# Plain fp32 products instead of split high and low parts in the tail of a two-layer cross-attention kernel

### What is the reference?

```python
# layer 0
xn, yn = layernorm(x, ln1_w, ln1_b), layernorm(ctx, ln2_w, ln2_b)
q = xn @ Wq; k, v = split(yn @ Wkv)
x = x + softmax(q @ k.T * hd**-0.5) @ v @ Wproj + bproj
x = x + gelu(layernorm(x, ln3_w, ln3_b) @ W1 + b1) @ W2 + b2
# layer 1
x = x + mha(h := layernorm(x, ln1), h)          # self attention over 1024 tokens
x = x + mha(layernorm(x, ln2), ctx)             # cross attention, 77 context rows
h = layernorm(x, ln3)
return x + gelu(h @ mlp_w1.T + b1) @ mlp_w2.T + b2
```

### What was edited?

In the tail, the factors of P1, of the queries, of the masked scores, of P2, and of the first hidden block's first product and the last block's second product of the MLP are kept in fp32 and multiplied by one plain fp32 matmul for each contraction tile. Their splits go; P1's and P2's products over the first 128 channels are issued ahead of the transposes of the second 128. The residual add is done for each token tile and alternates with its statistics. Weights SO, CQ and CO are copied by GpSimd instead of split. Several runs of `pe_warm` become shorter. Hidden blocks 1 to 7 of the first product and 0 to 6 of the second stay split.

```diff
+NSB = WB_SO
...
-        WH = sb("WH", [P, NWB, 512], F32R)
-        WL = sb("WL", [P, NWB, 512], F32R)
+        WH = sb("WH", [P, NSB, 512], F32R)
+        WL = sb("WL", [P, NSB, 512], F32R)
+        WF = sb("WF", [P, NWB - NSB, 512], F32)
...
-        KHL = sb("KHL", [P, 2, CT, L], F32R)
+        KF = sb("KF", [P, CT, L], F32)
+        KM = sb("KM", [P, CT, HPM, L], F32)
...
-        P1 = front(0, OT, 1, 0, xa=0)
-        A2 = front(0, OT, 0, 0, "l1_ln2_w", "l1_ln2_b", mi=0, urgent=True)
-        P2 = front(0, OT, 1, 0, xa=1)
-        M1 = front(0, OT, 0, 0, "l1_ln3_w", "l1_ln3_b", mi=1, urgent=True)
+        P1 = plain(0, OT, 0, xa=0)
+        A2 = plain(0, OT, 0, mi=0, norm=True)
+        P2 = plain(0, OT, 0, xa=1)
+        M1 = plain(0, OT, 0, mi=1, norm=True, split=True)
+        A2.w, A2.b, M1.w, M1.b, M1.slot = "l1_ln2_w", "l1_ln2_b", "l1_ln3_w", "l1_ln3_b", 0
...
+        def pe_plain_mm(f, blk, t, ct):
+            return nc.tensor.matmul(PS[:, 2 + t, 0:D], XF[:, ct, t * P:(t + 1) * P], wfull(blk, ct, 0, D),
+                                    start=(ct == 0), stop=(ct == CT - 1))
+        def pe_plain_first(pe, f, blk):
+            pe.wait_ge(*f["xfa"].at(1))
+            pe.wait_ge(*full["w_full"].at(blk - NSB + 1))
+            for t in range(OT):
+                pe_plain_mm(f, blk, t, 0)
+        def pe_plain_transposes(f):
+            for t in range(OT):
+                last = nc.tensor.transpose(PS[:, f.banks + 1 - t, t * P:(t + 1) * P], XA[:, f.xa, t, P:2 * P], identf[:])
+            last.then_inc(f["tr"].sem, 1)
+        def pe_plain_second(pe, f, blk):
+            for t in range(OT):
+                if t == 0:
+                    pe.wait_ge(*f["xfa"].at(2))
+                else:
+                    pe.wait_ge(*f["xfd"].at(1))
+                pe_plain_mm(f, blk, t, 1).then_inc(pj[id(f)]["pm"].sem, 1)
...
+        def pe_m1_plain(pe, F, n):
+            pe.wait_ge(*M1["xfa"].at(1))
+            pe.wait_ge(ld["mlp1"], 16)
+            for ct in range(CT):
+                if ct == 1:
+                    pe.wait_ge(*M1["xfd"].at(1))
+                last = nc.tensor.matmul(PS[:, 2, 0:n], w1_raw(ct, 0), XF[:, ct, 0:n], start=(ct == 0),
+                                        stop=(ct == CT - 1))
+            last.then_inc(F["m1"].sem, 1)
+        def pe_m2_plain(pe, F, i, tiles):
+            pe.wait_ge(*F["gelu"].at(i + 1))
+            for t in range(tiles):
+                last = nc.tensor.matmul(PS[:, 4 + t, 0:D], GF[:, i % 2, t * P:(t + 1) * P], w2_raw(i),
+                                        start=False, stop=True)
+            last.then_inc(F["m2"].sem, 1)
...
         def pe_group_q(pe, m):
-            pe.wait_ge(*A2["xl"].at(CT))
-            pe.wait_ge(*split["w_low"].at(WB_CQ + 1))
-            split_mm(PS[:, 4 + m, 0:OWN], [(wsq(WH, WB_CQ, ct, m * P, P), wsq(WL, WB_CQ, ct, m * P, P),
-                                            XTH[:, A2.slot, ct, 0:OWN], XTL[:, A2.slot, ct, 0:OWN])
-                                           for ct in range(CT)]).then_inc(q2["q_mm"].sem, 1)
+            pe.wait_ge(*A2["xfa"].at(1))
+            pe.wait_ge(*full["w_full"].at(WB_CQ - NSB + 1))
+            for ct in range(CT):
+                if ct == 1:
+                    pe.wait_ge(*A2["xfd"].at(1))
+                last = nc.tensor.matmul(PS[:, 4 + m, 0:OWN], wfull(WB_CQ, ct, m * P, P), XF[:, ct, 0:OWN],
+                                        start=(ct == 0), stop=(ct == CT - 1))
+            last.then_inc(q2["q_mm"].sem, 1)
         def pe_group_scores(pe, g):
             t, m = GROUPS[g]
-            pe.wait_ge(*q2["q_low"].at(m + 1))
-            pe.wait_ge(*km["k_mask"].at(2 * CT))
+            pe.wait_ge(*q2[f"q_bias{m}"].at(1))
+            pe.wait_ge(*km["k_mask"].at(CT))
             pe.wait_ge(*G2["g_shift"].at(g - 1))
-            cols = slice(t * P, (t + 1) * P)
             for b in range(2):
                 heads = slice(b * HPM // 2, (b + 1) * HPM // 2)
-                last = split_mm(PS[:, 2 * (g % 2) + b, 0:HPM // 2 * L],
-                                [(QHI[:, m, cols], QLO[:, m, cols],
-                                  KM[0][:, m, heads, :].rearrange("p h n -> p (h n)"),
-                                  KM[1][:, m, heads, :].rearrange("p h n -> p (h n)"))])
+                last = nc.tensor.matmul(PS[:, 2 * (g % 2) + b, 0:HPM // 2 * L], QF[:, m, t * P:(t + 1) * P],
+                                        KM[:, m, heads, :].rearrange("p h n -> p (h n)"), start=True, stop=True)
             last.then_inc(G2["g_smax"].sem, 1)
...
+        def act_plain(act, f, ct, n):
+            act.wait_ge(*f["tr"].at(ct + 1))
+            nc.scalar.copy(XF[:, ct, 0:n], PS[:, f.banks + ct, 0:n]).then_inc(f["xfa"].sem, 1)
+        def act_norm_plain(act, f):
+            act.wait_ge(*f["tr"].at(1))
+            nc.scalar.activation(XF[:, 0, 0:OWN], PS[:, f.banks, 0:OWN], ACT.Identity,
+                                 scale=col(f.w, 0), bias=col(f.b, 0)).then_inc(f["xfa"].sem, 1)
+        def act_high(act, f):
+            for ct, xf in ((0, "xfa"), (1, "xfd")):
+                act.wait_ge(*f[xf].at(1))
+                nc.scalar.copy(XTH[:, f.slot, ct, 0:OWN], XF[:, ct, 0:OWN]).then_inc(f["xh"].sem, 1)
...
+            if F is F1 and i == HB - 1:
+                return
...
+        def dve_plain(dve, f):
+            dve.wait_ge(*f["tr"].at(CT))
+            nc.vector.tensor_copy(XF[:, 1, P:OWN], PS[:, f.banks, P:OWN]).then_inc(f["xfd"].sem, 1)
+        def dve_norm_plain(dve, f):
+            dve.wait_ge(*f["tr"].at(CT))
+            nc.vector.tensor_scalar(XF[:, 1, 0:OWN], PS[:, f.banks + 1, 0:OWN], col(f.w, 1), col(f.b, 1),
+                                    ALU.mult, ALU.add).then_inc(f["xfd"].sem, 1)
+        def dve_low(dve, f):
+            for ct, xf in ((0, "xfa"), (1, "xfd")):
+                dve.wait_ge(*f[xf].at(1))
+                dve.wait_ge(*f["xh"].at(ct + 1))
+                nc.vector.tensor_tensor(XTL[:, f.slot, ct, 0:OWN], XF[:, ct, 0:OWN],
+                                        XTH[:, f.slot, ct, 0:OWN].bitcast(F32), ALU.subtract).then_inc(f["xl"].sem, 1)
...
+        def dve_plain_stats(dve, f, nxt, before):
             st = pj[id(f)]
             dve.wait_ge(*st["xb"].at(f.n))
-            for i in range(f.n // 2):
-                dve.wait_ge(*st["pm"].at(i + 1))
-                xs = X[:, f.t0 + 2 * i:f.t0 + 2 * i + 2, :].rearrange("p t c -> p (t c)")
-                nc.vector.tensor_tensor(xs, PS[:, bank + i, :], xs, ALU.add).then_inc(st["pev"].sem, 1)
+            dve.wait_ge(*before[0].at(before[1]))
+            for t in range(f.n):
+                dve.wait_ge(*st["pm"].at(t + 1))
+                nc.vector.tensor_tensor(X[:, t, :], PS[:, 2 + t, 0:D], X[:, t, :], ALU.add).then_inc(st["pev"].sem, 1)
+                dve.wait_ge(*st["pev"].at(t + 1))
+                nc.vector.bn_stats(bst[:, t, :], X[:, t, :]).then_inc(nxt["bn"].sem, 1)
+            for t in range(f.n):
+                dve.wait_ge(*nxt["bn"].at(t + 1))
+                nc.vector.bn_aggr(mv[:, nxt.mi, t, :], bst[:, t, :]).then_inc(nxt["bn2"].sem, 1)
...
-            pe_warm(6)
+            pe_warm(1)
+            join(pe, C1, "exped")
+            pe_plain_first(pe, P1, WB_SO)
             join(pe, C1, "osummed")
-            pe_transposes(P1, [1])
-            pe_warm(4)
-            pe_project(pe, P1, WB_SO, 2)
+            pe_plain_transposes(P1)
+            pe_warm(1)
+            pe_plain_second(pe, P1, WB_SO)
             pe_warm(14)
-            join(pe, P1, "xl")
             pe_norm_transposes(pe, A2)
-            pe_warm(8)
+            pe_warm(1)
             pe_group_q(pe, 0)
             pe_group_q(pe, 1)
             pe.wait_ge(*cx[1]["c_vb"].at(1))
-            pe_warm(4)
+            pe_warm(1)
             for s in range(NG + 4):
                 if s < NG:
                     pe_group_scores(pe, s)
                     pe_group_back(pe, s - 4)
                 if 0 <= s - 3 < NG:
                     pe_group_values(pe, s - 3)
-
-                pe_warm_bank(WARM2[s], 0)
+                if s == NG + 2:
+                    pe.wait_ge(*G2["g_out"].at(NG // 2))
+                    join(pe, G2, "g_shift")
+                    pe_transposes(P2, [0])
+                pe_warm_bank(WARM2[s], 2)
+            pe_plain_first(pe, P2, WB_CO)
             join(pe, G2, "g_out")
-            pe_transposes(P2)
-            pe_warm(5)
-            pe_project(pe, P2, WB_CO, 2)
+            pe_plain_transposes(P2)
+            pe_warm(1)
+            pe_plain_second(pe, P2, WB_CO)
             pe_warm(14)
             pe_norm_transposes(pe, M1)
-            pe_warm(8)
+            pe_warm(1)
+            join(pe, pj[id(P2)], "pev")
+            pe_m1_plain(pe, F1, OWN)
+            pe_warm(2)
+            join(pe, split1, "w_low")
             join(pe, M1, "xl")
-            join(pe, split1, "w_low")
-            join(pe, pj[id(P2)], "pev")
-            for i in range(HB):
```

(172 more changed lines are left out.)

### What does the profiler show before the change?

One profiled execution on the slowest core, in us unless ns is written; L12 is line 12 of the kernel. 1 busy time (PEld: TensorE's weight loads), 2 busy tenths in 40 slices (PEclk: granted clock), 3 DMA queues, 4 the chain that ended last, 5 costly groups with the idle time before them and its releaser, 6 DMA issues.

```text
span 273.9 us, 4841 instructions; the slowest of 8 cores (268.1 to 273.9 us)
## 1 busy us (share of the span) xinstructions
PE 241.4 (88%) x1737; PEld 162.3 (59%) x1737; DVE 154.4 (56%) x308; ACT 138.7 (51%) x266; POOL 111.3 (41%) x181
## 2 busy tenths in 40 slices
PE   7599765989968999999997879997999788899895
PEld 6377552444637998978893437443344354766494
DVE  0474464453763846555558673777485454863432
ACT  1245332677694265456642344776578712353272
POOL 5125656766072199750002341510876923000300
PEclk9858995999997999999999989999799999999999
DMA  6983685624210000001576834158000000000001
GB/s 118 284 303 81 180 235 158 200 87 154 77 17 0 0 2 0 0 4 34 156 186 168 189 96 137 49 152 246 3 2 6 0 0 2 0 2 0 0 4 38
DMA packets 11059, 23.06 MB, mean 84 GB/s; under 512 B 2670, under 2 KB 7867, under 8 KB 10331
## 3 DMA queue, kind: packets, MB, share of 16 engines
q1 hardware_dynamic: 11035, 22.75, 30.3%
HBM read 18.58 MB, written 3.92 MB: 82 GB/s over the span
## 4 chain that ended last, share of the span: by engine, by line
PE 64%; DVE 13%; DMA 9%; ACT 6%; issue 4%; POOL 2%; SPq 1%; DVEq 0%; ACTq 0%; POOLq 0%
PE PS L356 8%; PE PS L358 7%; PE PS L357 7%; PE PS L564 5%; PE PS L538 5%; PE PS L523 4%; PE PS L455 3%; PE PS L408 3%; PE PS L407 3%; PE PS L411 3%; PE PS L348 3%; DVE XTL L796 3%; PE PS L480 3%; DMA X<-x 3%; PE PS L338 2%
## 5 line engine op out<-in xcount | busy, mean ns | idle before, releaser
L736 ACT ACTIVATE PTG<-PS 128x512 f32<-128x512 f32 x64 | 35.0, 597 | 6.8 <-PE PS L538 6.2
L952 DVE TENSOR_REDUCE nmax<-PS 128x2 f32<-128x1024 f32 x24 | 29.2, 1222 | 11.0 <-PE PS L523 11.0
L1004 POOL TENSOR_SCALAR var_eps<-mv 128x4 f32<-128x4 f32 (+1 forms) x8 | 2.2, 269 | 80.0 <-DVE mv L771 64.2
L356 PE MATMUL PS<-XTH,WH 128*128 128x512 f32 (+1 forms) x72 | 27.8, 386 | 4.8 <-DVE XTL L796 4.8
L838 DVE TENSOR_TENSOR GHL<-PTG,GHL 128x512 fp32r<-128x512 f32 (+1 forms) x24 | 17.2, 718 | 26.0 <-ACT GHL L686 26.0
L358 PE MATMUL PS<-XTL,WH 128*128 128x512 f32 (+1 forms) x72 | 26.6, 369 | 0.0
L357 PE MATMUL PS<-XTH,WL 128*128 128x512 f32 (+1 forms) x72 | 26.5, 368 | 0.0
L538 PE MATMUL PS<-QS,STK 115*128 115x256 bf16 x128 | 24.1, 281 | 2.4 <-DMA QS<-nrow 1.9
L523 PE MATMUL PS<-STK,QS 112*128 112x512 bf16 x64 | 23.8, 394 | 1.9 <-DVE nmax L952 1.8
L681 ACT ACTIVATE PTG<-PS,colv 128x512 f32<-128x512 f32 (+1 forms) x24 | 14.8, 617 | 16.3 <-PE PS L358 16.3
L703 ACT ACTIVATE PTG<-PS 77x512 f32<-77x512 f32 x32 | 17.3, 592 | 10.4 <-PE PS L455 10.1
(11 more groups left out here) (149 smaller groups left out, 530.9 us busy)
## 6 DMA issues: line engine op xcount, KB each, us to landing
STK<-q_parts SPq DMA_DIRECT2D x8, 384.0 KB, 4.6
STK<-k_parts SPq DMA_DIRECT2D x8, 384.0 KB, 5.1
VWT<-weights SPq DMA_DIRECT2D x4, 512.0 KB, 3.7
PARTS<-weights_mlp SPq DMA_DIRECT2D x1, 2048.0 KB, 10.3
VWT<-weights SPq DMA_DIRECT2D x1, 1792.0 KB, 15.7
q_parts<-PARTS SPq DMA_DIRECT2D x12, 128.0 KB
k_parts<-PARTS SPq DMA_DIRECT2D x12, 128.0 KB
QS<-q_parts SPq DMA_DIRECT2D x4, 384.0 KB, 6.9
```

Of the source, the lines that this page charges most:

```text
L356: nc.tensor.matmul(out, lh, rh, start=(k == 0), stop=False)
L736: nc.scalar.activation(PT[:, k % EXPS, :], PS[:, st_bank(s, e), :], ACT.Exp, scale=SCALE).then_inc(C1["exped"].sem, 1)
L952: nc.vector.tensor_reduce(nmax1[:, c, q, j:j + 2], PS[:, smax_bank(m):smax_bank(m) + 2, :], AX.X, ALU.max, negate=True).then_inc(C1["maxed ...
```

### How fast was the old version?

| | |
|---|---|
| time, median of 3 | 275.95 us (275.36 to 277.4) |
| span of the profiled execution (slowest core) | 273.9 us |
| its tail, from the last output transposes of the self attention | about 220 to 273.9 us |
| PE busy | 241.4 us (88%) |
| DVE busy | 154.4 us (56%) |
| ACT busy | 138.7 us (51%) |
| POOL busy | 111.3 us (41%) |
| chain that ended last | PE 64%, DVE 13%, DMA 9%, ACT 6%, issue 4%, POOL 2% |

### What was predicted before the run?

The last 54 us were taken as a serial chain waiting mostly for conversions, residual adds or norms. Terms 1.5 + 2.3 - 0.4 + 1.2 + 1.3 - 0.15 = 5.75 us off 275.95 gave 270.2 us, range 267.0 to 272.8.

### What happened to the run time?

Run time went down by 2.5%.

The changed kernel takes 269.8 us (median of 4 runs, 269.6 to 270.69) against 276.67 us for the kernel before in the same session; ratio 0.9749, 95% interval 0.9711 to 0.9787. It is 2.5% faster.

The account below looks back on a forecast made before the run.

Parts of the forecast that it names:

- First projection: First projection in the tail: low part, its handover and half the products leave the path, add halved; 1.5 us off.
- Queries and first scores: Queries in the tail: urgent chain shrinks to one conversion, second query split and a warm run go; 2.3 us off.
- Groups: Score groups in the tail: each becomes four passes where it had three, giving 0.4 us back.
- Second projection: Second projection: same savings as the first, but early products start late and hold up the transposes; 1.2 us off.
- MLP: MLP: one conversion less starts the pipeline 1.3 us earlier, pace unchanged, last plain product costs 0.15 us more.
- The price of a plain product: Plain fp32 products: each recorded as two matmuls, estimated at two passes per matmul, so 0.48 us a product.
- The way to slower: From second projection on: fewer warm matmuls halve the clock, doubling some 13 us of PE work: 283 us; slower 0.04.

### Why was the prediction right, and where its terms were off?

The forecast was 270.2 us (267.0 to 272.8), from a tail shortened by 5.75 us. Measured were 269.8 us, and in the traces a tail of 42.73 us instead of 48.92 us, 6.19 us less. The kernel before took 276.67 us in that session and not the 275.95 us that the forecast started from; its four runs lie between 275.36 and 277.41 us. The time agrees better than its parts: the groups lost nothing where 0.4 us was put down, the queries gained 0.4 us less than was put down, and the second projection 0.5 us more. That the first two cancelled was luck.

**The main cause.** Plain fp32 operands take a conversion out of every handover of a serial chain: one copy or activation stands where a high part, its fp32 value and a low part stood. With the new order, short warm runs and the full clock on both sides, the tail took 46.93 us with split operands and 42.73 us with plain ones: 4.20 of the 6.19 us. That pair swaps the conversions and the products together, and no run put a conversion back without its products. But at the queries the trace tells them apart. Their twelve split matmuls took 1.70 us before (231.24 to 232.94) and the four plain products 1.99 us after, while the stretch ahead of them, from the norm's transposes to the first product, fell from 3.02 to 1.31 us.

**Plain operands and short warm runs only pay together.** TensorE is now awaited so briefly that its warm matmuls can be shortened too. With the new order and long warm runs in both, the tail took 47.11 us with split operands and 47.39 us with plain ones: the long runs ended later than the plain operands were ready. With split operands the short runs lose the clock: in the old order the slowest core took 53.08 us, 4.16 us more than before, and the kernel was 1.3% slower; in the new order one core of eight kept the clock and the others took 47.72 to 49.52 us.

**Order is a part, not the gain.** Early half products and adds for each tile, with split operands, gave 1.81 us with warm runs long enough for the clock (47.11 us) and 1.99 us with short ones on the one core that kept it. Taken out of the changed kernel, they cost 1.28 us at full clock (44.01 us). The change of order needs the clock as well: without the early products, the clock fell on five cores, and the slowest tail was 45.70 us.

**First projection, forecast 1.5 us, measured 1.42** (6.57 to 5.15 us). The size is right, its parts less so. The conversion without its low part gave 0.57 us (from transposes to products 1.36 us before, 0.79 us after). The products came 0.97 us sooner to the add (1.81 and 0.84 us), where 0.7 us was put down: the first add no longer waits for the second tile. Halving the add, put at 0.35 us, gave nothing behind it: from the first add to the norm's transposes 3.35 us passed before and 3.46 us after.

**Queries and first scores, forecast 2.3 us, measured 1.90** (6.49 to 4.59 us). The shorter conversion gave 1.71 us of it (from transposes to products 3.02 and 1.31 us). The second split of the queries and the run of warm matmuls, which the term also counted, gave only 0.18 us: from the first product to the first scores 2.23 us passed before and 2.05 us after. Before, that split ran largely beside the second half of the query products, and the four plain products, 1.99 us, lie on the path now. The term was mis-sized by about 0.4 us.

**Groups, forecast 0.4 us lost, measured nothing** (13.77 and 13.79 us). The longer scores end inside waits for VectorE: ahead of the third group TensorE is idle for 0.78 us until the shift of the scores is done, as this row of the changed kernel's timeline says.

```profile
233.25 1.01 PE L670 MATMUL PS<-KM,PTG 128*128 128x308 f32 x3 [0.78 <-DVE PTG L1014]
```

**Second projection, forecast 1.2 us, measured 1.70** (7.09 to 5.39 us). The forecast took the first projection's savings and less, since the early products would hold up the last transposes. They do, by 0.5 us: the last output is normalised at 245.27 us and the transposes start at 245.78. What it missed is that more was to be saved here. The kernel before transposed and split both halves of the channels behind the last output, 1.97 us from transposes to products against 1.36 us in the first projection; now it is 0.57 us.

**MLP, forecast 1.15 us (a start 1.3 us earlier, less 0.15 us for the last plain product), measured 1.20.** The first Gelu comes 1.64 us earlier, and 0.44 us is given back behind it (15.00 to 13.80 us in all): 0.32 us between the first and the fourth Gelu, where the second block still waits for its split input, and 0.09 us behind the last Gelu, with the plain product. Splitting the MLP again cost 1.24 us at full clock.

**The price of a plain product**, put at 0.48 us for 256 columns, was 0.43 to 0.50 us: the eight records of four products took 1.73 us from their start to the next matmul with the original order put back, and 1.99 us from start to end at the queries of the changed kernel. The Trainium skill, "FP8 and Floating Point Precision", section "TensorE Precision Notes", says that true fp32 is four passes through the array. The trace agrees: four times the 0.12 us from one split matmul to the next is 0.48 us.

**The way to slower** that I named was a granted clock at half with fewer warm matmuls, at a price of some 13 us. It did not come in the changed kernel, whose tail ran at 1.00 on every window of the slowest core, but the mechanism is real: in the split kernel the same cut of warm matmuls took the clock to 0.50 over the products of the first projection, and the step from one split matmul to the next from 0.12 to 0.21 us. The price was over-sized, though: that kernel's tail lost 3.3 to 4.6 us, since the clock came back each time. What differs between the two is what TensorE did before each product. With the split operands and one warm matmul it was idle for 1.31 us before the first projection's transposes, 1.09 us before the second projection's products and 2.02 us before the queries; in the changed kernel for 0.31, 0.35 and 0.22 us, as the early products of both tiles fill the wait for the last heads. Two runs bear this out: without the early products the changed kernel lost the clock on five cores, and with them but split operands it was lost on seven. A row of the kernel with the cut alone, at the queries, and behind it the changed kernel's:

```profile
233.78 0.39 PE L356 MATMUL PS<-XTH,WH 128*128 128x256 f32 x1 [2.02 <-DVE XTL L796]
```

```profile
228.19 1.99 PE L657 MATMUL PS<-XF,WF 128*128 128x256 f32 x8 [0.22 <-ACT XF L727]
```

### What carries over to other kernels?

In a serial chain, count handovers and conversions before passes: here products that took longer, on operands that were ready, beat shorter ones that waited for two engines. Matmuls that only keep TensorE busy must be sized together with the waits that they fill; too many hold up real work (4.66 us here), too few lose the clock (3.3 to 4.6 us more than before over the eight cores). Try the two together: either one alone hides most of what the change is worth. When an experiment changes a wait of TensorE, read the granted clock of each stage first, or the clock's price is taken for the change's.

### What did the runs show of the hardware?

The granted clock fell behind idle stretches of which none lasted longer than 1.31 us. In the split kernel with cut warm matmuls, idle times of 0.39, 0.49, 1.31 and 0.49 us between short groups of matmuls preceded a clock of 0.50 on the slowest core, at which one split matmul followed the last after 0.21 us. Which core it hit differed: another core of that run, idle for 0.39, 0.49, 1.51 and 0.70 us, kept 1.00 there, and with plain products in the original order, five of eight cores fell in the first projection and three did not, at nearly the same idle times (1.26 us on one that fell, 1.48 us on one that did not). What decides between them was not tried. The Trainium skill, "TensorE: Matmul & The Clock Gate", section "A second HAM failure mode: psum-queue depth-cycling", tells of a kernel whose small idles between groups of matmuls made the clock swing between its two levels; the runs here agree in that the clock went between 0.50 and 1.00 around such idle times, but on some cores and not on others.
